# Post-LN attention and feed-forward layer on one core: the first batch's x loaded at once, casts moved from VectorE to ScalarE, two parts moved in the feed-forward opening

## The edit

- SP issues all four quarters of batch 0's x at once, each on its own semaphore `x0_in[k]`: quarters 0 and 1 into `xraw`, quarters 2 and 3 into the two halves of `rp`, which is free until the first RoPE.
- ACT casts `xH(k)` and `wqH(k)` for batch 0 (8 casts that DVE had); DVE keeps the four `wqL`. DVE's first RoPE operation also waits for `xsplit`, since `rp` is read by POOL's split.
- `wo` has a semaphore of its own, `wo_in`; the first RoPE waits for the five constants alone, and the split of `wo` in step 1 for `wo_in`.
- The three parts of query tile 0 go into `masked`, the other two tiles' into `parts`. ACT's `high` of query tile 0 waits for no DMA, that of query tile 1 for the key tile's.
- In the first feed-forward pair DVE computes the h of the third unit (`silu(2, 0)`) before unit 0's `accumulate`, after a wait for unit 0's down product (`y_done`); the third weight of the second block (`weights(3, 1, 2)`) moves from before unit 0's `accumulate` to after unit 1's.

```diff
                     for k in range(KT):
-                        if k < 2:
-                            sp.dma_start(xraw[:, k], xt[0, :, k, :]).then_inc(xt_in[k], 16)
+                        sp.dma_start(first_x(k), xt[0, :, k, :]).then_inc(x0_in[k], 16)
                         sp.dma_start(raw_q[:, k], wqkv[:, k]).then_inc(wq_in[k], 16)
-                    for k in range(2, KT):
-                        sp.wait_ge(xsplit, k - 1)
-                        sp.dma_start(xraw[:, k % 2, :], xt[0, :, k, :]).then_inc(xt_in[k % 2], 16)
-                    for dst, src in ((cs[:], cos), (sn[:], sin), (idb[:], ident), (mk, mask), (idf[:], identf),
-                                     (raw_o, wo)):
+                    for dst, src in ((cs[:], cos), (sn[:], sin), (idb[:], ident), (mk, mask), (idf[:], identf)):
                         sp.dma_start(dst, src).then_inc(raw_in, 16)
+                    sp.dma_start(raw_o, wo).then_inc(wo_in, 16)
...
+                    for k in range(KT):
+                        act.wait_ge(x0_in[k], 16)
+                        act.activation(xH[:, k], first_x(k), ACT.Copy).then_inc(xhigh, 1)
+                        act.wait_ge(wq_in[k], 16)
+                        act.activation(wqH[:, k], raw_q[:, k], ACT.Copy).then_inc(wq_high, 1)
                     for n, (tile, r) in enumerate(FIRST):
-                        if n == 1:
+                        if n == 2:
                             act.wait_ge(k_in[0], 96)
-                        if n == 2:
-                            act.wait_ge(q_in[0], 96)
-                        high(r)
-                        middle(r)
+                        high(r, first_parts(n))
+                        middle(r, first_parts(n))
...
+                            if first and u == 0:
+                                dve.wait_ge(y_done, QT)
+                                silu(2, 0)
                             if first and u == 2:
                                 for m in range((B - 1) * KT + 2, B * KT):
                                     turned_low(m)
-                            if not (last and u == UNITS - 1) and not (first and u == 0):
+                            if not (last and u == UNITS - 1) and not (first and u < 2):
                                 silu(n + 1, (u + 1) % 2)
...
                             if first and u == 0:
-                                weights(3, 1, 2)
+                                pass
...
                             accumulate(n, FIRST_PAIR[u] % B if first else b)
+                            if first and u == 1:
+                                weights(3, 1, 2)
...
                     for k in range(KT):
-                        high_x(0, k)
-                        dve.wait_ge(wq_in[k], 16)
-                        a = link(dve.tensor_copy(wqH[:, k], raw_q[:, k]))
-                        dve.wait_ge(chain, a)
+                        dve.wait_ge(wq_high, k + 1)
                         dve.tensor_tensor(wqL[:, k], raw_q[:, k], wqH[:, k].bitcast(F32), ALU.subtract).then_inc(wsplit, 1)
-                    dve.wait_ge(raw_in, 6 * 16)
+                    dve.wait_ge(raw_in, 5 * 16)
                     dve.wait_ge(wsplit, KT)
+                    dve.wait_ge(xsplit, KT)
```

More of the change, by code:

```diff
@@ L166, in layer @@
         raw_in = sem("raw_in")
+        wo_in = sem("wo_in")
+        x0_in = [sem(f"x0_in{i}") for i in range(KT)]
+        wq_high = sem("wq_high")
         xn_in = sem("xn_in")
@@ L308, in layer, with first_x, first_parts @@
             raw_o = raw[:, Q0 + KT * NC:].rearrange("p (k n) -> p k n", k=KT)
+            def first_x(k):
+                return xraw[:, k] if k < 2 else rp[:, k - 2]
+            def first_parts(n):
+                return masked if n == 1 else parts
             def g_bank(parity):
@@ L351, in stack_q @@
                             if Q_PARTS[n] == part:
+                                src = first_parts(r) if isinstance(r, int) and r < len(FIRST) else parts
                                 sp.dma_start(Qs[HD * n:HD * (n + 1), 8 * i:8 * i + 8, :],
-                                             parts[:, part, :]).then_inc(q_in[i], 16)
+                                             src[:, part, :]).then_inc(q_in[i], 16)
                     def keep_k(r, part, done):
@@ L499, in split_x @@
                         pool.wait_ge(xhigh, b * KT + k + 1)
-                        pool.tensor_tensor(xL[:, k], xraw[:, k % 2], xH[:, k].bitcast(F32), ALU.subtract
+                        pool.tensor_tensor(xL[:, k], xraw[:, k % 2] if b else first_x(k), xH[:, k].bitcast(F32), ALU.subtract
                                            ).then_inc(xsplit, 1)
@@ L596, in begin_ffn, with high, middle @@
                         sigmoid(1, 1)
-                    def high(r):
+                    def high(r, to=parts):
                         act.wait_ge(added, r + 1)
-                        act.activation(parts[:, 0], rp[:, 0], ACT.Copy).then_inc(hi_out, 1)
-                    def middle(r):
+                        act.activation(to[:, 0], rp[:, 0], ACT.Copy).then_inc(hi_out, 1)
+                    def middle(r, to=parts):
                         act.wait_ge(rest, r + 1)
-                        act.activation(parts[:, 1], rp[:, 1], ACT.Copy).then_inc(mid_out, 1)
+                        act.activation(to[:, 1], rp[:, 1], ACT.Copy).then_inc(mid_out, 1)
                     def exp_unit(g, n):
@@ L800, in high_x @@
                     def high_x(b, k):
-                        dve.wait_ge(xt_in[k % 2], (b * 2 + k // 2 + 1) * 16)
+                        dve.wait_ge(xt_in[k % 2], ((b - 1) * 2 + k // 2 + 1) * 16)
                         dve.tensor_copy(xH[:, k, :], xraw[:, k % 2, :]).then_inc(xhigh, 1)
@@ L863, in first_tile @@
                         dve.wait_ge(hi_out, r + 1)
-                        dve.tensor_tensor(rp[:, 1], rp[:, 0], parts[:, 0], ALU.subtract).then_inc(rest, 1)
+                        to = first_parts(n)
+                        dve.tensor_tensor(rp[:, 1], rp[:, 0], to[:, 0], ALU.subtract).then_inc(rest, 1)
                         dve.wait_ge(mid_out, r + 1)
-                        dve.tensor_tensor(parts[:, 2], rp[:, 1], parts[:, 1], ALU.subtract).then_inc(lo_out, 1)
+                        dve.tensor_tensor(to[:, 2], rp[:, 1], to[:, 1], ALU.subtract).then_inc(lo_out, 1)
                     CH_SECTION = 2 * QT + 1
-                    CH_FIRST = 2 * KT
+                    CH_FIRST = KT
                     def section(sec):
@@ L914, in section @@
                                     k = n // 2 - 1
+                                    if k == 0:
+                                        dve.wait_ge(wo_in, 16)
                                     a = link(dve.tensor_copy(woH[:, k], raw_o[:, k]))
```

## What the kernel has to compute

```
q, k, v = x @ Wq.T, x @ Wk.T, x @ Wv.T      # 32 query heads, 8 key/value heads of 16
q, k    = rope(q), rope(k)
attn    = softmax(causal(q k^T / 4))        # 4 query heads share a key/value head
x       = layernorm(x + (attn v) @ Wo.T)
W1, W2, W3 = base + mean|w - base| * sign(w - base)   # for each weight and its base
x       = layernorm(x + (silu(x @ W1.T) * (x @ W3.T)) @ W2.T)   # 1792 inner features
```

## Where the time went without the edit

| what | us |
|---|---|
| runs | 997.4, 993.1, 989.89 |
| median | 993.1 |
| the profiled execution's own time | 995.51 |
| its span, first to last instruction | 993.7 |
| TensorE busy in it | 897.1 (90%) |
| DVE, ACT, POOL busy | 719.9, 354.0, 258.2 |
| mean granted TensorE clock | 0.965 |

### One profiled run, no edit

One profiled execution on the slowest core, in us unless ns is written; L12 is line 12 of the kernel. 1 busy time (PEld: TensorE's weight loads), 2 busy tenths in 40 slices (PEclk: granted clock), 3 DMA queues, 4 the chain that ended last, 5 costly groups with the idle time before them and its releaser, 6 DMA issues.

```text
span 993.7 us, 15538 instructions
## 1 busy us (share of the span) xinstructions
PE 897.1 (90%) x5186; PEld 609.5 (61%) x5186; DVE 719.9 (72%) x1896; ACT 354.0 (36%) x681; POOL 258.2 (26%) x323
## 2 busy tenths in 40 slices
PE   3278998899998999899897999999999999999993
PEld 2144444355443545444476888888888888888882
DVE  7587775776776777766558778777877787778777
ACT  0126665655765556654932111111111111111133
POOL 2046444654357342411333010111011101110000
PEclk9579999999999999999998999999999999999997
DMA  5747776745567623420341011011101110110004
GB/s 174 93 152 175 217 193 209 175 152 137 124 183 189 149 73 82 104 67 23 131 161 63 1 64 42 23 63 63 60 3 63 63 63 0 63 63 0 1 12 159
DMA packets 49692, 95.28 MB, mean 96 GB/s; under 512 B 11424, under 2 KB 25760, under 8 KB 48608
## 3 DMA queue, kind: packets, MB, share of 16 engines
q1 hardware_dynamic: 49632, 94.53, 34.1%
HBM read 66.72 MB, written 14.02 MB: 81 GB/s over the span
## 4 chain that ended last, share of the span: by engine, by line
PE 73%; DVE 11%; DMA 6%; issue 4%; SPq 3%; ACT 2%; POOL 1%; ACTq 0%; DVEq 0%; POOLq 0%
PE PS L970 19%; PE PS L971 18%; PE PS L972 18%; PE PS L1069 5%; PE PS L1096 5%; DVE masked L822 5%; PE PS L1086 4%; DMA Qs<-parts 2%; PE PS L1088 2%; SPq L352 1%; DMA xraw<-xt 1%; DMA o_dram<-Oe 1%; DVE rp L814 1%; ACT Pt L612 1%; DMA Qs<-wo 1%
## 5 line engine op out<-in xcount | busy, mean ns | idle before, releaser
L822 DVE CUSTOM_DVE_ANT_0 masked<-PS,mkw 128x384 bf16<-128x384 f32 (+3 forms) x512 | 230.3, 485 | 109.8 <-PE PS L1069 107.1
L612 ACT ACTIVATE Pt<-PS 128x512 f32<-128x512 f32 (+1 forms) x352 | 190.6, 562 | 153.7 <-PE PS L1088 132.8
L1069 PE MATMUL PS<-Ks,Qs 96*128 96x384 bf16 (+3 forms) x512 | 134.0, 314 | 46.9 <-DVE negM L822 31.2
L970 PE MATMUL PS<-XH,WH 128*128 128x512 f32 x448 | 174.4, 389 | 0.7 <-DVE XL L777 0.7
L972 PE MATMUL PS<-XH,WL 128*128 128x512 f32 x448 | 174.3, 389 | 0.0
L971 PE MATMUL PS<-XL,WH 128*128 128x512 f32 x448 | 174.3, 389 | 0.0
L565 ACT ACTIVATE sg<-PS 128x512 f32<-128x512 f32 x56 | 33.6, 600 | 371.1 <-PE PS L972 371.1
L1086 PE MATMUL PS<-Qs,Ks 99*128 99x256 bf16 (+3 forms) x512 | 139.8, 306 | 3.8 <-DMA Qs<-mT 1.9
L724 DVE TENSOR_TENSOR y<-PS,y 128x512 f32<-128x512 f32 x224 | 138.9, 681 | 1.1 <-PE PS L972 1.1
L472 POOL TENSOR_TENSOR Wr<-Wr 128x512 f32<-128x512 f32 x42 | 53.8, 1312 | 312.6 <-DMA Wr<-wall 312.6
L1069 PEld LDWEIGHTS PS<-Ks,Qs 96*128 96x128 bf16 x512 | 41.4, 99 | 149.5 <-DVE negM L822 100.7
(11 more groups left out here) (101 smaller groups left out, 1233.6 us busy)
## 6 DMA issues: line engine op xcount, KB each, us to landing
co<-wall SPq DMA_DIRECT2D x42, 512.0 KB, 5.7
Wr<-wall SPq DMA_DIRECT2D x42, 512.0 KB, 4.8
Qs<-parts SPq DMA_DIRECT2D x96, 128.0 KB, 3.9
o_dram<-Oe SPq DMA_DIRECT2D x32, 256.0 KB, 3.4
xraw<-xt SPq DMA_DIRECT2D x16, 256.0 KB, 4.0
Oc<-o_dram SPq DMA_DIRECT2D x16, 256.0 KB
y<-x SPq DMA_DIRECT2D x4, 1024.0 KB, 8.2
Inv<-inv_dram SPq DMA_DIRECT2D x16, 256.0 KB
```

The source lines that it names most:

```text
L612: act.activation(Pt[:, t % 2, h:h + m, P * t:S], PS[:, BANKS_P2[(g[0] * NU + n) % 3], 0:m * w].rearrange("p (m w) -> p m w", m=m), ACT.Exp ...
L822: least = dve.tensor_tensor_reduce(masked[:, (g[0] * NU + n) % 2, i * w:(i + 1) * w], bank, mkw[:, S - w:S], -1.0, -MASKED, ALU.add, ALU.m ...
L970: pe.matmul(dst, stH, moH, start=(k == 0), stop=False)
L1069: last = pe.matmul(bank[:, i * w:(i + 1) * w], Qs[0:ROWS, GH * g[1] + h0 + i, P * t:P * (t + 1)], Ks[0:ROWS, g[1], 0:w], start=True, stop= ...
```

## On the chip

New time over old: 0.9881, so faster.

| kernel | runs | median us | range us | ratio to before, 95% interval |
|---|---|---|---|---|
| before | 4 | 992.01 | 989.89 to 997.4 | 1 |
| changed | 4 | 979.64 | 976.25 to 985.8 | 0.9881 [0.9851, 0.9912] |

The medians differ by 12.4 us. The two profiled executions, 995.5 and 985.8, differ by 9.7: the profile of the change is that of its slowest run, and that of before lies 3.5 above its median. In the page's part 1 (columns as in the earlier trace rows) TensorE's busy time has barely moved, so what went is standing.

The account below looks back on a forecast made before the run. TensorE, busy 897.1 of 993.7 us, was taken as the bound, so only its standing could be won. Gains of 9.1 at the start and 3.6 at the opening took 993.1 to 980.4, said as 980.5; range 974 to 988.

Parts of the forecast that it names:

- T: Start of the first RoPE: forecast 16.8 us, 4.5 earlier than before, between 15.3 and 19.4.
- if the first 4 us from 9.9 on are slow again: At the start, TensorE's first matmuls run slow, leaving 12 of the key tile's 21, which end at 16.6 us.
- the fifth: At the start, a fifth of GpSimd's three subtractions (4.50 us) passes beside VectorE's, which therefore end at 14.4.
- the upper end of my range: At the start, ScalarE's last cast was forecast to end at 10.5 to 11.5 us.
- T+19.2: Query tile 0's stacking DMAs land 19.2 us after the first RoPE starts, 6.7 behind the key parts.
- T+21.6: Late bound for query tile 0's stacking DMAs: landing 21.6 us after the first RoPE starts, as before.
- I carry the 9.1 to the end: The first maxima's 9.1 us gain at the start was taken to last through all later groups.
- some 2 us: At the feed-forward opening, TensorE stands about 2 us for the weight moved into its way.
- charge of 1.4 for the clock: At the feed-forward opening, 1.4 us taken off the gain for low clock after TensorE's stand, bounds 0 and 2.8.
- Rival B: No price of the clock at the opening, T at 15.3: gains 10.6 + 5.0, time 977.5; chance 0.18.
- Its two terms: The forecast gains: 9.1 us at the start and 3.6 us at the feed-forward opening, together 12.7.
- Rival C: Slower: TensorE stays at 1.2 GHz through more of batch 0's groups; 25 us more cancels the gain; chance 0.07.

Follow-up runs that it names:

- e6: The changed kernel with VectorE again waiting for wo ahead of the first RoPE; 979.2 us, ratio 0.9882 to the kernel before.
- e11: The changed kernel run once more, unaltered; 978.5 us, ratio 0.9851 to the kernel before.
- e5: The changed kernel with the high parts of x and the weights cast by VectorE again; 984.1 us, ratio 0.9921 to the kernel before.
- e7: The changed kernel with two buffers for the first batch's x, quarters 3 and 4 loaded later; 976.4 us, ratio 0.9859 to the kernel before.
- e3: The changed kernel with query tile 0's parts back in the buffer shared with the key tile's; 983.8 us, ratio 0.9914 to the kernel before.
- e8: e4 with the third tile's six stacking DMAs held until query tile 0's have landed; 981.4 us, ratio 0.9900 to the kernel before.
- e1: The kernel before with the feed-forward reordering alone; 988.6 us, ratio 0.9961 to the kernel before.
- e2: The changed kernel with the old feed-forward order, so the new start alone; 984.2 us, ratio 0.9920 to the kernel before.
- e4: The changed kernel with the moved weight slice one place later, behind the third unit's h; 978.0 us, ratio 0.9845 to the kernel before.
- e9: e4 with 58 unused matmuls while TensorE waits for query tile 0; 980.3 us, ratio 0.9891 to the kernel before.

## Review

### Why the prediction was right, and where not

The forecast was 980.5; the time is 979.64. By its steps:

- **T**, 16.8 forecast between 15.3 and 19.4, came at 14.65 (14.48 to 15.48 in nine kernels): the lower bound was too high. The step that failed is "if the first 4 us from 9.9 on are slow again". The slow matmuls were as forecast, some four microseconds of them, but they began at 7.65: the first of GpSimd's subtractions was over before VectorE's memsets ended, so VectorE's first met none that had begun, and took 0.96 us. The forecast's own 1.04 us from 6.64 on would have put that start at 7.7. TensorE ended last, as forecast. How long it stays slow goes with T: in the nine kernels its clock rises between 10.9 and 13.5 us, and T is latest, 15.46 and 15.48, in the two where it rises last (e6, e11).
- **VectorE and GpSimd.** I had 1.04 and 1.50 us for one that runs alone, a fifth of GpSimd's done side by side, and VectorE's end at 14.4; it came at 13.44. The first of each, which met least of the other, take 0.96 and 1.26. One after the other that is 6.59 + 4 x 0.96 + 3 x 1.26 = 14.2, so 0.8 of GpSimd's 3.8 us passed beside VectorE: the fifth held, the durations were too long. The 1.50 of the earlier trace rows was read beside VectorE and is 0.24 longer than the first one here. The Trainium skill ("SBUF — State Buffer", Who interferes with whom) has the two shut each other out; that gives the 14.2, and these rows are a little shorter.
- **Casts, wo, x.** ScalarE's last cast ended at 11.5, the upper end of my range (eight casts; those of quarter 0 stand ahead of the list shown for ScalarE). e5 shows that the casts carry 3.3 to 4.3 us of the gain in T (18.74 against 14.48 to 15.48). Of wo's semaphore and the four buffers, e6 and e7 show that either alone is worth 0 to 1 us while the other is there. The text put 2.7 us on wo; with the casts back on VectorE, 2.6 are left (21.32 to 18.74), and by e6 that wait is gone by the earlier issue alone.
- **Stacking.** Tile 0's DMAs were issued from T+9.2, as forecast; scores at T+19.4, forecast T+19.2; e3 confirms the old distance. The reason was half right: the engines are full (1.18 at 122 GB/s, where the first loads moved 406), but tile 0's end is its own landing, which comes over a microsecond after the last bytes and hardly moves when the third tile is held back, as e8 shows. The Trainium skill ("DMA: Bandwidth & Descriptors", Why small descriptors are slow) exempts transfers within SBUF from the cost of small pieces; these traces don't show what slows them, only that they run at a third of the loads' rate.
- **First maxima** 9.1 us earlier forecast, between 6.5 and 12.1; 10.9 measured, 9.6 against e1's old start. (The 6.5 takes the bound of T alone; with the T+21.6 of the stacking it would be 4.1.) "I carry the 9.1 to the end" agrees with the mean of the traces and with e2's 7.9 us (5.2 to 10.7), not with the first profile.
- **The opening.** Without the clock I had 5.0, measured 5.1. The stand of "some 2 us" was 1.56 and e4 took it away. The charge of 1.4 for the clock was not due: the clock did not fall at the short stand. (The window that the forecast named for it, with TensorE busy for 0.85 of 2 us, was not followed at once by one at 0.50: the one between, 70 to 72 us, has 0.89.) At the old stand of 5.2 us it had fallen, so the change saved that too: e2, with the low clock for a shorter time, puts 1.0 of the 5.1 on it. Rival B had the clock right.
- **Sum.** 12.7 forecast; 12.4 by the medians, 11.8 (8.7 to 14.8) by the ratio, and 14.8 (12.7 to 16.8) by e11, the same kernel once more. That the forecast lies so near is partly luck. Its two terms were both too cautious, by 1.8 and 1.5 us against the trace of before: the stages gain 10.9 + 5.1 = 16.0 there. But both stages were long in that one trace: the same start ran 1.3 us shorter in e1, and the same opening 1.0 shorter in e2. Against those two the changed kernel gains 9.6 + 4.1 = 13.7, which the times bear out. Rival C, a start that turns into low-clock work, is not seen: its 25 us more at 1.2 GHz are in no trace (attention has 33 us at that level in before, 24 to 46 in the kernels with a new start), and attention is on average as long as with the old start.

### To carry to other kernels

Take the time of an operation for a sum from an instance that met no other engine: read beside one, it may hold a wait already (1.50 us here against 1.26). When several late arrivals are moved at once, take them out one by one: of four edits at this start two (casts on another engine, a buffer of its own for the second tile) were worth some four microseconds each, and two nothing that shows. But where two edits cure the same wait, as the early loads and wo's semaphore do, taking out one at a time shows neither, and only a run without both would. And compare profiles stage by stage over several kernels with the same stage before explaining a loss, or trusting a gain, that one pair of them shows.

### What was not expected of the hardware

- A landing within SBUF is seen more than a microsecond after the DMA engines have run dry (e8: share 0.16 in 32 to 34 us, 0.00 from 32.7 on, landing at 33.94).
- TensorE's clock stayed at 2.4 GHz behind stands of 1.56 us in dense work and of 0.40 us ahead of sparse work. It fell in the last 0.2 us of a stand of 2.19 us (e9, behind 58 products in a row), and before the end of stands of 5.2 us (before, e2).
- The same instructions from the first maxima to the first sigmoid took 451.5 to 463.2 us in single executions.
